# Attention of a small vision tower: the values one pair further ahead, and two tiles of the output projection inside the pair sequence

### What does this kernel compute?

```python
h = tokens(x)                                  # (16, 36, 192), layer norm + projection
q, k, v = heads(layernorm(h) @ w_qkv)          # 12 heads of 64
dots = einsum('bhid,bhjd->bhij', q, k) * scale
se = dots.mean(axis=1, keepdims=True)          # mean over heads
dots = where(diagonal, -inf, dots)
dots = where(among the 27 largest of the row, dots, -inf) + se
out = einsum('bhij,bhjd->bhid', softmax(dots), v)
h = h + out @ w_out + b_out
h = h + experts(layernorm(h))                  # one common expert, 8 routed ones
```

### Which lines change?

There are four buffers of values instead of two; the two new ones lie in columns of `region_experts` that the routed experts' first weights fill later, so that load now also waits for the last `av`. `values(s)` stands directly behind `dots(s)`. The output projection of tile 0 follows `av(2)` in step 5, and ScalarE copies its result to SBUF; that of tile 1 stands between `probs_T(4)` and `av(4)` in step 7. Tile 2 still stands between `probs_T(6)` and `av(6)`. ScalarE's steps are written out instead of looped, with `v_out(s)` first.

```diff
+OUT_BANK = (2, 3, 4, 5, 4)
...
+        first_out = work[:, 6600:6600 + D]
+        for i in (6, 7):
+            vv.append(region_experts[:, i * INNER:(i + 1) * INNER].rearrange("p (h d) -> p h d", h=HEADS))
...
             sp.wait_ge(v_mm, PAIRS)
+            sp.wait_ge(av_mm, PAIRS)
             sp.dma_start(w1a[0:DH, 0:COMMON], w1[0:DH, 1:EXP]).then_inc(w1_in, 16)
...
             values(1)
-            for s in range(3, PAIRS):
-                dots(s)
-                probs_T(s - 3)
-                values(s - 1)
-                av(s - 3)
-            pe.wait_ge(wo_in, 16)
+            values(2)
...
+            for s in range(3, PAIRS):
+                dots(s)
+                if s == 6:
+                    pe.wait_ge(first_out_ev, 1)
+                values(s)
+                probs_T(s - 3)
+                if s == 7:
+                    pe.wait_ge(v_ev, PAIRS)
+                    out_proj(1)
+                av(s - 3)
+                if s == 5:
+                    pe.wait_ge(wo_in, 16)
+                    pe.wait_ge(v_ev, 6)
+                    out_proj(0)
+            probs_T(PAIRS - 3)
+            av(PAIRS - 3)
+            probs_T(PAIRS - 2)
             pe.wait_ge(d_ev, PAIRS)
-            out_proj(0)
-            probs_T(PAIRS - 3)
-            values(PAIRS - 1)
-            av(PAIRS - 3)
-            out_proj(1)
-            probs_T(PAIRS - 2)
             out_proj(2)
             av(PAIRS - 2)
             probs_T(PAIRS - 1)
...
             def pair(s, par):
+                if s < PAIRS:
+                    v_out(s)
                 pT_out(s - 3)
                 exps(s - 2, par)
                 o_out(s - 3)
-                v_out(s - 1, 1 - par)
+                if s == 5:
+                    act.wait_ge(om_mm, 1)
+                    nc.scalar.activation(first_out, ps[:, OUT_BANK[0], 0:D], ACT.Copy).then_inc(first_out_ev, 1)
```

More of the change, by code:

```diff
@@ L311, in build @@
             "qk_ev", "v_ev", "dots_ev", "pT_ev", "oT_ev"))
+        first_out_ev = sem("first_out_ev")
         top8, dropped, se_sum, se_done, logit, rmax, shifted, expd, summed, invd, probs = (sem(n) for n in (
@@ L516, in av @@
                         mm = nc.tensor.matmul(ps[64 * odd:64 * odd + 64, 6, m * PT:(m + 1) * PT],
-                                              vv[s % 2][0:PT, 2 * m + odd, :], pT[0:PT, odd * HP + m, :, :],
+                                              vv[s % 4][0:PT, 2 * m + odd, :], pT[0:PT, odd * HP + m, :, :],
                                               start=True, stop=True)
@@ L560, in _ @@
             values(1)
-            for s in range(3, PAIRS):
-                dots(s)
-                probs_T(s - 3)
-                values(s - 1)
-                av(s - 3)
-            pe.wait_ge(wo_in, 16)
+            values(2)
             def out_proj(t):
                 pe.wait_ge(o_ev, min(PAIRS, (t * P + rows(t) + PT - 1) // PT))
-                wait(pe, h2_done, t - 1)
-                bank = 4 + t % 2
+                if t == TT - 1:
+                    pe.wait_ge(h2_done, TT - 2)
+                bank = OUT_BANK[t]
                 for m in range(HP):
@@ L934, in residual @@
                 n = rows(t)
-                dve.wait_ge(om_mm, t + 1)
-                nc.vector.tensor_tensor(out=h[0:n, t, :], in0=ps[0:n, 4 + t % 2, 0:D], in1=h[0:n, t, :],
+                if t:
+                    dve.wait_ge(om_mm, t + 1)
+                else:
+                    dve.wait_ge(first_out_ev, 1)
+                nc.vector.tensor_tensor(out=h[0:n, t, :], in0=(ps[0:n, OUT_BANK[t], 0:D] if t else first_out), in1=h[0:n, t, :],
                                         op=ALU.add).then_inc(h2_done, 1)
@@ L1193, in _, with v_out @@
                                              scale=(nscq[:, m:m + 1], 1.0)[which]).then_inc(qk_ev, 1)
-            def v_out(s, par):
+            def v_out(s):
                 act.wait_ge(v_mm, s + 1)
-                wait(act, av_mm, s - 1)
-                nc.scalar.activation(vv[par][0:PT].rearrange("p (c h) d -> p c (h d)", c=2), ps[0:PT, 2:4, 0:384],
+                wait(act, av_mm, s - 3)
+                nc.scalar.activation(vv[s % 4][0:PT].rearrange("p (c h) d -> p c (h d)", c=2), ps[0:PT, 2:4, 0:384],
                                      ACT.Copy).then_inc(v_ev, 1)
@@ L1222, in _ @@
             exps(0, 0)
-            v_out(0, 0)
-            v_out(1, 1)
+            for s in range(3):
+                v_out(s)
             def pair(s, par):
+                if s < PAIRS:
+                    v_out(s)
                 pT_out(s - 3)
@@ L1241, in _ @@
             common_high_out(1)
-            with act.Fori(2, PAIRS // 2) as i:
-                for par in range(2):
-                    pair(2 * i + 1 + par, 1 - par)
+            for s in range(5, PAIRS + 1):
+                pair(s, s % 2)
             exps(PAIRS - 1, 1)
```

### What did one profiled run look like?

One profiled execution on the slowest core, in us unless ns is written; L12 is line 12 of the kernel. 1 busy time (PEld: TensorE's weight loads), 2 busy tenths in 40 slices (PEclk: granted clock), 3 DMA queues, 4 the chain that ended last, 5 costly groups with the idle time before them and its releaser, 6 DMA issues.

```text
span 213.2 us, 4701 instructions
## 1 busy us (share of the span) xinstructions
PE 170.7 (80%) x1707; PEld 131.0 (61%) x1707; DVE 142.8 (67%) x576; ACT 67.4 (32%) x126; POOL 70.1 (33%) x76
## 2 busy tenths in 40 slices
PE   0017573999999968877799989799799999999970
PEld 0003233998899956766688878787655555566660
DVE  0568996646566999999998965878223466555340
ACT  0007816100565435555544533640001211011100
POOL 4000940042100366556573302038100344443441
PEclk9999675799999999999999999999999999999997
DMA  5999995000599994000006930001450211210120
GB/s 134 238 237 257 283 396 237 0 2 0 173 291 221 310 418 193 0 5 5 0 3 148 221 77 0 2 19 40 89 162 21 55 56 40 57 37 22 37 58 18
DMA packets 8331, 24.31 MB, mean 114 GB/s; under 512 B 3010, under 2 KB 5773, under 8 KB 7861
## 3 DMA queue, kind: packets, MB, share of 16 engines
q1 hardware_dynamic: 7318, 22.00, 36.3%
q0 software_dynamic: 992, 2.02, 3.3%
HBM read 21.10 MB, written 2.91 MB: 113 GB/s over the span
## 4 chain that ended last, share of the span: by engine, by line
PE 51%; DVE 27%; DMA 8%; issue 5%; POOL 4%; SPq 1%; ACT 1%; POOLq 1%; DVEq 0%
PE ps L682 10%; PE ps L462 7%; PE ps L705 7%; DVE region_tokenizer L787 6%; DVE work L898 6%; DMA region_tokenizer<-xk_dram 5%; PE ps L575 5%; PE ps L493 5%; DVE work L887 3%; POOL xg_scratch L1356 3%; PE ps L506 3%; PE ps L694 3%; DVE work L884 2%; PE ps L725 2%; PE ps L516 2%
## 5 line engine op out<-in xcount | busy, mean ns | idle before, releaser
L682 PE MATMUL ps<-region_experts,work 96*64 (+1 forms) x64 | 22.4, 492 | 0.1
L684 PE MATMUL ps<-second_up_w,work 96*64 96x384 f32 (+1 forms) x64 | 22.4, 492 | 0.0
L1265 ACT ACTIVATE work<-ps 128x768 f32<-128x768 f32 x8 | 6.5, 812 | 49.6 <-PE ps L684 49.6
L462 PE MATMUL ps<-region_tokenizer 120*128 120x192 f32 (+1 forms) x80 | 16.4, 364 | 4.8 <-DVE region_tokenizer L787 4.8
L462 PEld LDWEIGHTS ps<-region_tokenizer 120*128 120x128 f32 (+1 forms) x80 | 14.5, 206 | 6.0 <-issue 5.7
L705 PE MATMUL ps<-region_experts,work 128*64 x96 | 17.0, 329 | 0.5 <-DVE work L1100 0.5
L1365 POOL DMA_INDIRECT work<-acc_scratch,row_i x8 | 10.7, 1341 | 19.5 <-DMA out_dram<-work 17.4
L506 PE MATMUL ps<-cst,pblk 128*72 128x128 f32 x96 | 12.0, 275 | 6.4 <-POOL pblk L1326 6.3
L707 PE MATMUL ps<-second_down_w,work 128*64 128x192 f32 x96 | 17.1, 329 | 0.0
L898 DVE MATCH_REPLACE8 work<-work 128x36 f32<-128x36 f32 x96 | 16.0, 181 | 0.0
L1326 POOL TENSOR_TENSOR pblk<-work 64x432 f32<-64x432 f32 x14 | 13.0, 926 | 6.3 <-DVE work L911 2.9
(11 more groups left out here) (172 smaller groups left out, 442.2 us busy)
## 6 DMA issues: line engine op xcount, KB each, us to landing
region_experts<-w_dram SPq DMA_DIRECT2D x2, 2304.0 KB
region_experts<-w_dram SPq DMA_DIRECT2D x1, 4608.0 KB, 29.5
region_tokenizer<-pk_dram SPq DMA_DIRECT2D x5, 576.0 KB, 15.9
wq_s<-wqkv_dram SPq DMA_DIRECT2D x1, 2304.0 KB, 19.8
region_tokenizer<-xk_dram SPq DMA_DIRECT2D x4, 540.0 KB, 8.1
xg_scratch<-work SPq DMA_DIRECT2D x2, 388.0 KB
region_experts<-w1c_dram SPq DMA_DIRECT2D x2, 384.0 KB, 5.5
work<-xg_scratch SPq DMA_DIRECT2D x8, 96.0 KB, 2.0
```

The costliest lines, as they stand in the source:

```text
L462: mm = nc.tensor.matmul(ps[0:rows(t), PROJ_BANK[t], 0:D], xc[0:ROWS, s, t * P:t * P + rows(t)], weff[0:ROWS, s, :], start=(s == 0), stop=( ...
L682: nc.tensor.matmul(ps[0:GS, c, 0:384], xT[par][0:n, k, 0:GS], w[0:n, bass.ds(e, 1), cols], start=(k == 0), stop=(k == 1))
L684: mm = nc.tensor.matmul(ps[GS:P, c, 0:384], xT[par][0:n, k, GS:P], wb1[par][0:n, k, cols], start=(k == 0), stop=(k == 1))
```

### How fast was the old version?

| What | Value |
|---|---|
| median of 3 runs | 215.51 us (214.57 to 219.79) |
| profiled execution | 215.1 us, its span 213.2 us |
| TensorE busy | 170.7 us (80%) |
| VectorE busy | 142.8 us (67%) |
| ScalarE, GpSimd busy | 67.4 us, 70.1 us |
| 100.5 to 106.6 us (6.1 us): busy TensorE, VectorE, ScalarE, GpSimd | 4.70, 5.89, 2.90, 3.83 us |
| 106.6 to 112.7 us (6.1 us): the same | 6.10, 5.88, 2.90, 3.84 us |

### What was expected?

VectorE was taken to pace the pair sequence up to about 102 us (busy 5.9 of each 6.1 us step), with the seventh pair then waiting for its probabilities; 215.5 + 0.6 - 0.1 gave about 216.0 us, range 214.0 to 218.5.

### What happened to the run time?

The edit cost 2.8% of the run time.

The changed kernel took 221.66 us (220.88 to 228.07, 10 runs) beside 215.75 us for the kernel before (214.57 to 219.79, 10 runs): a ratio of 1.0285, 95% interval 1.0245 to 1.0325. It is slower by nearly 6 us, outside the predicted 214.0 to 218.5. The profiled execution took 221.89 us, its span 220.1 us against 213.2.

What follows compares the result with a forecast made beforehand.

Steps and rivals of the forecast that it cites:

- step 6: Pair sequence: projection, scores and values put transposes 1.3 us back, delaying ScalarE's exponential of pair 4; VectorE held about 0.6 us.
- nothing comes back: TensorE's tail: of some 6 us taken out, almost none is gained, as the seventh pair's transposes wait for probabilities.
- released by VectorE's row sums: Seventh pair: VectorE's row sums release GpSimd's normalising, which before the change finished the probabilities at 116.51 us.
- The sum: Whole kernel: 215.5 + 0.6 - 0.1, about 216.0 us.
- A rival underrated: the clock: TensorE's tail: idling brings the lower clock, some 5 us of work at half speed, about 221 us; slower by over 2%: 0.12.
- the 4.28 us: Tail: time between starts of the seventh and last pairs' transposes before the change; nothing behind the seventh pair was to change.
- the one named: TensorE's tail: idle gap from about 113.6 to 117 us, given as what could bring the lower clock.
- The experts' weights: Later load, from about 124 us: should still land before the scatter at 142 us.

### Why was the prediction wrong: the gain was rightly denied, the largest loss not seen?

**The main cause.** The changed kernel is slower (221.66 against 215.75 us) because the values, moved one pair ahead, stand in front of the first pair's transposed probabilities on TensorE in step 3 (the step that makes the scores of pair 3), and ScalarE takes the next exponential only after it has copied those values and those transposes out of PSUM. VectorE, which sets the pace, stood still for 3.46 us in step 3. With the exponential moved to the head of ScalarE's steps, and TensorE's order left alone, VectorE's wait was gone. Two smaller losses add to it: 0.63 us of the same kind in step 6, and 2.24 us by a lower clock of TensorE. Together they are 6.3 us of the 6.5 us by which the stretch from GpSimd's first normalising to the last pair's transposes grew (49.60 against 43.10 us).

**Right: nothing comes back.** The prediction said that the 6 us taken out of TensorE's tail would gain almost nothing (0.1 us in its sum), as the seventh pair's transposes would wait for their probabilities. They did, for 1.92 us. That GpSimd's normalising of this pair is released by VectorE's row sums was read into the row, which names no releaser; it fits, as VectorE's reciprocal of the sums ended at 113.92 + 0.23 = 114.15 us and the normalising started at 114.37. With the exponential first and idle matmuls that kept the clock up, and so with all three losses taken away, the stretch took 43.11 us, against 43.10 before the change.

**Right, and near in size: step 6.** It said that the first tile's projection, scores and values ahead of the transposes would put its transposes 1.3 us back, delay an exponential and hold VectorE by about 0.6 us. The wait was 0.63 us, and the pair came 0.7 us late.

**The step that failed: step 6 as the only place of delay.** The sum holds 0.6 us for step 6 and nothing for step 3, for which the same reckoning was not made. There two blocks of values, where none stood before, and the scores of pair 3 go ahead of the first transposes, from 79.57 to 84.24 us. Each block is 1.8 to 1.9 us of work. All values also use the same two PSUM banks, and each block waits until ScalarE has emptied them: 0.90 us ahead of the first block and 0.32 us ahead of the second. The transposes started at 84.24 instead of 79.70 us, the exponential at 86.05 instead of 81.55. Before, VectorE's row sums came 0.7 us after the exponential's end; of the 4.5 us of delay, 0.3 us was there before the first normalising and 0.7 us was this slack, and 3.46 us remained as a wait. The delay is thus mostly the work of the two blocks, 3.7 us; the waits for PSUM add 1.2 us, which four buffers in SBUF did not spare, and 0.8 us of all this falls where TensorE had waited for the probabilities before. That more PSUM banks would shorten it is not shown: no run tried it.

**A rival underrated: the clock.** The sum kept the 4.28 us from the seventh pair's transposes to the last pair's; they became 6.52. That TensorE, idle in the tail, would be granted its lower clock was given as the way to a slower time, with too small a chance (12% for slower by over 2%), and with 5 us as its cost. It happened, though behind an earlier gap than the one named, ahead of the sixth pair's transposes: TensorE was idle from 113.04 to 114.81 us, and from 117 to 125 us its granted clock was 0.50, which is 1.2 GHz of 2.4. The cost was 2.24 us, for part of the slow time was spent waiting anyway: the transposes took 2.77 instead of 1.50 us and the projection behind them 3.12 instead of 2.12. That the 221 us named for this rival lies near the measured 221.66 is chance, as the clock made little over a third of the loss. With 12 matmuls that nobody reads put into the gaps, the clock stayed at 1.00, the 6.52 us went back to 4.29, and the changed kernel took 220.07 us. The Trainium skill says in "TensorE: Matmul & The Clock Gate", part 1 on the clock gate, that activity releases the throttle and that an idle array goes at 1.2 GHz; these traces agree, 0.50 and 1.00 of the full clock.

**Ruled out.** With the projection of tiles 0 and 1 put back alone, the 3.5 us wait stayed and the stretch was 3.56 us longer than before the change: the projection is not the main cause. ScalarE's written-out steps were kept in all runs, also in the one whose stretch came back to 43.11 us, so the writing out costs nothing that shows. The experts' weights, now loaded only after the last weighted values, delayed next to nothing: the scatter of the tokens is as late as the last pair's transposes, 6.82 us, and the span is 6.9 us longer.

**Open.** With the exponential first and no added work, the four timed runs went from 215.59 to 220.51 us; only one of them has a trace, with the low clock in it. Whether the clock falls in all of them wasn't tried. Nor was a run made with the values alone put back; that they are the cause follows from TensorE's order in step 3 and from the two runs above, one without the projection in the sequence, one with the exponential first.

### What carries over to other kernels?

When work is pulled ahead on an engine that has slack, go through every step from the first one on, and ask which short instruction of a shared queue (here ScalarE's exponential) now stands behind it and which paced engine waits for that; the first steps, where the pipeline fills, have the least room. Count the buffers in every place that is reused: here four SBUF buffers did not spare the waits for two PSUM banks, 1.2 us. And work taken out of an engine's tail that then waits for another engine is no gain, and can cost the clock, here 2.24 us.

### What was not expected of the hardware?

The residual of tile 0 now adds two operands from SBUF instead of one from PSUM. Beside GpSimd's normalising, it took three times as long. VectorE's timeline, first before (where one operand is in PSUM), then after:

```profile
115.67 0.34 DVE L936 TENSOR_TENSOR h<-ps,h 128x192 f32<-128x192 f32 x1
```

```profile
120.25 1.06 DVE L950 TENSOR_TENSOR h<-work,h 128x192 f32<-128x192 f32 x1
```

The add of 0.34 us also stood within a normalising (114.37 to 116.51 us); now it ends at 121.31 us, 0.2 us after GpSimd's normalising does (118.96 + 2.14 = 121.10). It lay off the path. VectorE's two subtractions of 128 x 432 in the kernel before, both with two operands in SBUF, differ in the same way: 0.61 us at 112.77 with GpSimd idle, 1.10 us at 114.65 beside the normalising. The Trainium skill says in "SBUF — State Buffer", the section on the two separate sides, that VectorE and GpSimd hold a shared pair of ports as an exclusive lock, also for a VectorE operation with two SBUF inputs against a GpSimd operation that reads SBUF; these rows agree with it, 1.06 against 0.34 us, but no run here isolates it.

An f32 matmul of 128 x 128 with 128 x 192 took 0.34 to 0.39 us in the rows of the idle matmuls (5.47 us for 16, 1.57 us for 4), as two records each, twice what had been reckoned from one record.
